# A two-layer transformer stack on one core: the head's first statistics in two batches, and ScalarE's table load and weight wait moved

**Profile.** How to read it: one execution, slowest core, us unless ns; L and a number is a source line. 1 busy time by engine, 2 the same in 40 slices (tenths; PEclk the granted TensorE clock), 3 DMA queues, 4 the chain that set the end, 5 groups by cost and what they waited for, 6 DMA issues and landing times.

```text
span 1201.9 us, 15751 instructions
## 1 busy us (share of the span) xinstructions
PE 719.6 (60%) x3925; PEld 480.0 (40%) x3925; DVE 806.7 (67%) x2298; ACT 537.3 (45%) x1169; POOL 646.6 (54%) x662
## 2 busy tenths in 40 slices
PE   2458888887767410000149836777678468878880
PEld 1124444434345300000127624555534247777770
DVE  2799898898853418888830167999945865444445
ACT  3346666666547500000024316777645225444444
POOL 1799999999965400000057732444421237777770
PEclk9679999999989555555559969999789559999995
DMA  3876564563320150000051120000011001111117
GB/s 100 210 158 142 124 152 108 135 138 82 71 79 18 35 140 0 0 0 0 0 170 53 51 77 1 1 1 1 1 38 33 1 16 46 50 48 50 48 49 218
DMA packets 68283, 79.52 MB, mean 66 GB/s; under 512 B 7521, under 2 KB 42721, under 8 KB 68225
## 3 DMA queue, kind: packets, MB, share of 16 engines
q1 hardware_dynamic: 61568, 65.21, 22.0%
q0 software_dynamic: 6656, 13.64, 3.5%
HBM read 31.71 MB, written 13.57 MB: 38 GB/s over the span
## 4 chain that ended last, share of the span: by engine, by line
issue 32%; POOL 30%; PE 17%; DVE 12%; ACT 5%; DMA 3%; POOLq 0%; SPq 0%; DVEq 0%; ACTq 0%
POOL x_rows L1941 5%; POOL top_d L1951 5%; DVE hid L1628 4%; POOL decays L1835 4%; POOL arena L1835 4%; POOL arena L1826 3%; POOL norm_rs L1814 3%; POOL R L1839 3%; PE ps L927 3%; PE ps L841 2%; PE ps L858 2%; DVE hid L1727 2%; PE ps L744 1%; PE ps L712 1%; PE ps L722 1%
## 5 line engine op out<-in xcount | busy, mean ns | idle before, releaser
L1884 POOL TENSOR_TENSOR xT<-dispatch,decays 128x512 f16<-128x512 f32 x2 | 2.1, 1046 | 182.9 <-DVE decays L1553 182.9
L806 PE MATMUL ps<-digits,count 128*128 128x16 f16 x56 | 10.9, 195 | 140.8 <-DVE xT L1492 140.8
L1941 POOL DMA_INDIRECT x_rows<-y_d,decays x72 | 77.5, 1076 | 30.8 <-issue 21.3
L1345 DVE TENSOR_TENSOR_SCAN decay_rows<-ps,decay_rows,arena 128x512 f32<-128x512 f32 x64 | 81.2, 1270 | 15.7 <-POOL arena L1826 15.1
L1038 ACT ACTIVATE xn<-R,norm_nb,norm_rs 128x128 f32<-128x128 f32 x160 | 64.8, 482 | 58.2 <-POOL norm_nb L1818 57.8
L1918 POOL TENSOR_TENSOR hid<-hid 128x512 f32<-128x512 f32 (+3 forms) x48 | 47.9, 997 | 78.3 <-DVE hid L1628 51.4
L1628 DVE RECIPROCAL hid<-hid 128x512 f32<-128x512 f32 (+3 forms) x32 | 83.2, 2619 | 7.8 <-ACT hid L1181 7.5
L1951 POOL DMA_INDIRECT top_d<-x_rows,decays x72 | 71.4, 992 | 29.7 <-issue 19.5
L1345 DVE TENSOR_TENSOR_SCAN decay_rows<-ps,arena 128x512 f32<-128x512 f32 x64 | 77.4, 1210 | 13.8 <-POOL arena L1826 13.8
L1233 ACT ACTIVATE hid<-ps,k_slots 128x128 f32<-128x128 f32 x288 | 81.7, 373 | 2.7 <-PE ps L986 2.7
L1835 POOL TENSOR_TENSOR arena<-decay_rows,q_quads 128x512 f32<-128x512 f32 x64 | 81.0, 1276 | 0.9 <-DVE decay_rows L1345 0.8
(11 more groups left out here) (281 smaller groups left out, 2029.5 us busy)
## 6 DMA issues: line engine op xcount, KB each, us to landing
moe_w<-v_sb SPq DMA_DIRECT2D x128, 256.0 KB, 4.9
X<-in_L_attn_x_dram SPq DMA_DIRECT2D x4, 512.0 KB, 6.0
moe_w<-in_L_ffn_w_dram SPq DMA_DIRECT2D x8, 256.0 KB, 4.8
moe_w<-in_L_ffn_w_dram SPq DMA_DIRECT2D x1, 2048.0 KB, 9.5
tokens_d<-xn SPq DMA_DIRECT2D x8, 256.0 KB, 2.3
decay_rows<-in_L_ffn_W_dram SPq DMA_DIRECT2D x1, 2048.0 KB, 10.2
R<-moe_d SPq DMA_DIRECT2D x4, 512.0 KB, 6.1
y_d<-xn SPq DMA_DIRECT2D x8, 256.0 KB, 2.3
```

What stands on the lines that cost most here:

```text
L1345: nc.vector.tensor_tensor_scan(state[:, dv, :], gamma_ps.to_broadcast([P, 512]), kv_ring[:, T % 4, :], state[:, dv, 511:512] if k % 2 else ...
L1941: nc.gpsimd.indirect_dma_start(out=block_x[:, b % 4, :], out_offset=None, in_=y_d, in_offset=bass.IndirectOffsetOnAxis(ap=token_of[:, b:b ...
```

**Starting point.**

- time, median of 3 runs: 1203.74 us (1203.45 to 1205.55)
- the profiled execution, its own time: 1203.99 us
- its span: 1201.9 us
- busy: VectorE, TensorE, GpSimd, ScalarE: 806.7, 719.6, 646.6, 537.3 us
- eight moment aggregates of the first batch (L1303): 0.64 us
- granted TensorE clock, 120 to 300, 300 to 390, 390 to 450 us: 1.00, 0.89, 0.54

**Task.**

```python
def layer_norm(x, g, b, eps=1e-05):
    mu = jnp.mean(x, axis=-1, keepdims=True)
    var = jnp.var(x, axis=-1, keepdims=True)
    return (x - mu) * jax.lax.rsqrt(var + eps) * g + b

# x here is already _layernorm(input)
for i in range(N_LAYERS):
    ln_x = layer_norm(x, ln1_g[i], ln1_b[i])
    p = ln_x @ proj_w[i] + proj_b[i]
    q, k, v, xo = jnp.split(p, 4, axis=-1)
    ...
    ret = jnp.einsum('bhlm,bhmd->bhld', scores, v)
    ...
    x = x + (ret * jax.nn.silu(xo)) @ reto_w[i] + reto_b[i]
    h = layer_norm(x, ln2_g[i], ln2_b[i])
    h = jax.nn.gelu(h @ ffn1_w[i] + ffn1_b[i], approximate=False) @ ffn2_w[i] + ffn2_b[i]
    x = x + h
```

**Change tried.** The head has three batches in place of two: the second holds only the first group's "in" normalisation, the third the second group's "in" and the third group's "first". GpSimd makes the second batch's scale and shift ahead of its wait for the weights. ScalarE loads its table as its first instruction and waits for the weights only before it copies the turned rows. VectorE takes the second batch before its wait for "x1". Everything in the loop has its batch number raised by one.

```diff
@@ -501,7 +501,7 @@
             offsets = (("in", p + 2, 0), ("first", p + 3, 0), ("ffn", p - 2, 0), ("fin", p - 4 - NG, NG),
                        ("y", p - 6 - NG, NG), ("score", p - 7 - NG, NG))
             return [(kind, k) for kind, k, off in offsets if 0 <= k < (NK if kind in ("in", "ffn") else NG)]
-        batches = [[("first", 0), ("first", 1)], [("in", 0), ("in", 1), ("first", 2)]]
+        batches = [[("first", 0), ("first", 1)], [("in", 0)], [("in", 1), ("first", 2)]]
         batches += [norms_of(p) for p in range(PERIODS)]
         norm_list = [x for batch in batches for x in batch]
         batch_of = {x: q for q, batch in enumerate(batches) for x in batch}
@@ -1017,7 +1017,7 @@
         def _(act):
             for s in names["act"]:
                 act.sem_inc(s, CREDIT)
-            inputs_in(act, "retention")
+            nc.scalar.preload_act_table(ACT.Silu)
             act.wait_ge(const_ok, 6)
 
             def normalise(kind, k):
@@ -1082,16 +1082,16 @@
                 nc.scalar.activation(hid[:, k % 2, f, :], ps_ring[(f + 1) % 2][:, :], ACT.Gelu,
                                      bias=ffn1_b[:, l, f:f + 1]).then_inc(h_sb, 1)
 
-            nc.scalar.preload_act_table(ACT.Silu)
-            for x in batches[0] + batches[1][:1]:
+            for x in batches[0] + batches[1]:
                 normalise(*x)
+            inputs_in(act, "retention")
             copy_in(0)
-            for x in batches[1][1:]:
+            for x in batches[2]:
                 normalise(*x)
             for i in range(4):
                 copy_projection(0, i)
             for p in range(PERIODS):
-                batch = batches[p + 1] if p else []
+                batch = batches[p + 2] if p else []
                 for dv in range(HD):
                     T = HD * p + dv
                     for x in batch:
@@ -1113,7 +1113,7 @@
                             gelu(p - 3, f)
                     if dv == 6 and NG <= p - 8 < NK:
                         copy_score(p - 8)
-                    for x in batches[p + 2]:
+                    for x in batches[p + 3]:
                         if x[0] == "in" and dv == 7:
                             normalise(*x)
 
@@ -1383,13 +1383,14 @@
                     ps_out[:, 0:4 * NE].rearrange("p (j e) -> p e j", e=NE)).then_inc(score_sb, 1)
 
             nc.vector.tensor_copy(gamma_ps, gamma_col).then_inc(gamma_ok, 1)
+            whole_batch(1)
             inputs_in(dve, "x1")
-            whole_batch(1)
+            whole_batch(2)
             for T in range(1):
                 key_value(T)
             dve.wait_ge(gamma_ok, 1)
             for p in range(PERIODS):
-                batch = batches[p + 2]
+                batch = batches[p + 3]
                 for dv in range(HD):
                     T = HD * p + dv
                     if T + 1 < HD * NK and not on_pool(T + 1):
@@ -1408,7 +1409,7 @@
                         if {"ffn": 1, "in": 2, "first": 3, "y": 3, "score": 4, "fin": 4}[x[0]] == dv:
                             stats_of(*x, last=x == max(batch, key=lambda x: ("ffn", "in", "first", "y", "fin", "score").index(x[0])))
                     if dv == 5 and batch:
-                        moments(p + 2)
+                        moments(p + 3)
                     if dv == 6 and NG <= p - 7 < NK:
                         add_feat(p - 7 - NG)
                     if T < HD * NK:
@@ -1855,8 +1856,9 @@
                 pool.wait_ge(fin_g, after(k - NG))
                 add_row(k, lnf_b[:, :]).then_inc(fin_b, 1)
 
+            root(1)
             inputs_in(pool, "retention")
-            root(1)
+            root(2)
             for T in range(1):
                 if on_pool(T):
                     key_value(T)
@@ -1875,8 +1877,8 @@
                         scale_final(p - 5)
                     if dv == 4 and NG <= p - 5 < NK:
                         shift_final(p - 5)
-                    if dv == 6 and batches[p + 2]:
-                        root(p + 2)
+                    if dv == 6 and batches[p + 3]:
+                        root(p + 3)
 
 
             pool.wait_ge(ids_ok, 1)
```

**Effect.** New time over old: 0.9927, so faster.

The changed kernel takes 1195.75 us (median of five, 1194.99 to 1198.21) against 1203.81 us (1203.45 to 1205.55): a ratio of 0.9927, with an interval of 0.9912 to 0.9942, which is 7.0 to 10.6 us less. The profiled execution took 1196.19 us.

A forecast was written before the change was run, and what follows sets the result against it. The prediction took the head, with engines idle between small dependent steps, to bound the kernel; normalising the projection's input 6.5 us sooner, with the extra round hidden, gave 1203.7 - 6.5 = 1197.2 us, range 1194.5 to 1201.0.

The forecast's parts named there:

- ScalarE starts normalising 2.6 us earlier: Head, ScalarE: normalising should start near 11.6 us instead of 14.2, with weight wait and table load off the path.
- A batch of one group brings its scale and shift 4 us sooner than one of three: Head, VectorE and GpSimd: one group should take 0.87 us of statistics, 0.3 of aggregates, an estimated 1.1 of power.
- The extra round of small operations: Head, two-group batch: ready near 20.0 us, just before ScalarE has copied the turned rows at about 20.4, so hidden.
- The lead is kept to the end: Behind the head: the gain is kept, as GpSimd is busy 88.83 us of 90 from 120 to 210 us.
- The sum of 6.5 us: Whole kernel: ScalarE normalises the projection's input 6.5 us sooner, and the time falls from 1203.7 to 1197.2 us.
- The way to a slower kernel: Later stages: TensorE's granted clock falls earlier, giving back all and more, about 1207 us; slower by over 0.2%: 0.03.

**Why the prediction was right, and where its sum was short.**

**The main cause** is the shorter chain of waits in the head. The first projected values are sent out at 24.47 us instead of 30.76, the first scan starts at 28.54 instead of 34.85, and these 6.3 us are still there, as 6.5, when the routing begins at 418 us. With the changed kernel's head held back by dummy activations until that transfer went out at 30.61 us, the kernel took 1204.77 us against 1203.19 of the kernel before in the same runs: the gain was gone. Held back further, to 37.58 us, it took 1209.24 us, where the changed kernel without a delay took 1197.57.

**ScalarE starts normalising 2.6 us earlier, because it waits neither for the weights nor for its table: right.** It started at 12.00 us instead of 14.23, which is 2.2 us; the other 0.4 us are that VectorE's first instruction, which waits for the transfer of `in_onehot`, started at 6.73 us in that profile and at 6.36 before. With ScalarE's order alone the transfer of the first values moved from 30.76 to 28.02 us and the time from 1203.19 to 1200.94. About half of the 2.6 us is the table load: with the table loaded early but the weights awaited first, the way from the weights' landing to the transfer of the first values was 12.42 us, and 13.72 with the load left behind the wait. The Trainium skill, "ScalarE: Activation LUTs" (What ACT_TABLE_LOAD costs), states some 1283 ns for the load and a drain of about 1380 ns beside it for each switch of set. The load agrees with the 1.28 us of the trace; of a drain nothing shows at this first load, as the activation starts 0.02 us behind it (14.23 us, after 12.93 and 1.28), and those two ways differ by 1.30 us, not by the 2.66 us of both.

**A batch of one group brings its scale and shift 4 us sooner than one of three: right.** Two groups fewer in the statistics, 0.38 instead of 0.90 us of aggregates, and 1.01 instead of 2.27 us of GpSimd's power, for which 1.1 had been estimated. With the smaller batch alone, the way from the weights' landing to the transfer shrank from 17.83 to 13.72 us. The prediction did not part the sum in this way, but the parts add up: 2.6 and 4.1 us make 6.7, and the change gives 6.3 in a profile whose first VectorE instruction started 0.37 us later.

**The extra round of small operations, for the two groups that were split off, is hidden: right, with little to spare.** Their scale and shift were expected at 20.0 us for a use at 20.4; they were ready at 20.35 and used at 20.70 us.

**The lead is kept to the end: right in the main.** GpSimd is busy 88.83 of the 90 us from 120 to 210 us before and after, and the lead is 6.3 us at the first scan and 6.5 where the routing begins.

**The sum of 6.5 us, and so 1197.2 us, came out 1.45 us short.** The step that failed is that everything behind the head takes the same time in every run. In the first runs the median fell by 8.1 us (7.0 to 10.6), which leaves 6.5 outside; in a later set of runs by 5.75 (4.5 to 8.9), which holds it. In the two profiles of the first runs, the lead, by which the same instruction starts sooner, went from 6.3 us at the first scan to 7.9 at the last addition. The largest part of that is TensorE's granted clock, which was 0.53 before against 0.59 of full speed in the matmuls of the last part's router, and 0.65 against 0.73 in the next stretch of it (the levels are 1.2 and 2.4 GHz); eight 512-column matmuls took 1.94 us and then 1.07. That made 2.4 us of lead, of which other stages took some back. The change is not its cause: the changed kernel with its head as late as before showed 0.66 and 0.74 there, and the kernel with ScalarE's order alone, which keeps the batches of before, gained the same 2.4 us. Other places went the other way: the first eight matmuls of the mixture of experts took 5.09 us before, 5.92 after the change, and 6.65 in the kernel with the delayed head.

So the extra is explained in the profiled pair only. In the medians it stays open, and a poor clock in the runs before is not a likely reason: the kernel before had 1203.81, 1203.19 and 1203.32 us in three sets of runs, while the changed kernel had 1195.75 and 1197.57. That the first of these two lies below the forecast and not above it is chance, of the size of the 3.2 us by which the time behind the first scan differs between the kernels of this study.

**The way to a slower kernel**, in which the clock falls earlier in the shifted program and takes back all and more, to 1207 us, did not come. What the granted clock was worth between these profiles was 1.6 us in eight matmuls (5.09 and 6.65) and 1.7 to 2.5 us in the router, not ten.

**What to carry to other kernels.**

Where a steady pipeline kept one engine full (here GpSimd, 98.7% from 120 to 210 us), almost all of what was taken off the chain that fills it came off the whole kernel, so read the head as a chain, and give the first step only the batch that the next one needs. Put each wait directly ahead of the first instruction that needs the data, and load a table while nothing else can run; but look for the second waiter, since VectorE's own wait for the weights, and the work behind it, ended just 0.3 us before ScalarE's rows came. One more such wait is left in the head and was not tried: the first input rows had landed about 4.8 us into the changed kernel (issued at 0.80 us, 4.0 us on their way), while VectorE began their statistics at 6.93 us, behind an instruction that waited for `in_onehot` until 6.73. When a gain of half a per cent is to be attributed, put the delay back with idle work and see whether the time returns, and follow one instruction per stage through the timelines of several kernels: a difference behind the changed part that shows against one profile of before in all of them, those without the change too, belongs to that profile.

**What the runs showed of the hardware.**

The time behind the first scan, for nearly the same instructions, varies by up to 3.2 us between the medians of different kernels and sets of runs. Two sources could be seen. One is the granted clock: around the same router matmuls it was 0.53, 0.59 and 0.66 in three profiles, and eight matmuls of the mixture of experts took 5.09, 5.92 and 6.65 us. The other is the landing of stores: the wait for the same store of score rows to HBM was 0.42 us in the changed kernel, 1.69 us in its second profile, and 2.25 us in the kernel with the smaller batch alone. The last weights landed at 12.26, 12.72 and 12.93 us in the three profiles in which ScalarE waits for them; the kernel before has that scatter on its path, and the changed one hasn't, as VectorE's rows come at 13.75 us.

GpSimd's power took 1.01 us on 4 columns, 1.68 on 8 and 2.27 on 12, so by a straight line through these an estimated 0.4 us of it doesn't depend on the columns. Eight dependent 128x512 activations in SBUF took 6.74 us, 0.84 us each.
